# Gathering most of the last two tiles, and bringing block ids to the partitions by a transfer and a ScalarE copy

## What was changed

Tables 9, 2, 21, 4, 22, 7, 8 and 24 are gathered in tiles 14 and 15 (six turns each instead of four), and the blocks of the hot tables are cut anew: 40 blocks instead of 46. The ring of gathered rows becomes one list of ten groups of four tables. The ids of a block come as 16-bit integers, by a transfer that broadcasts them to 125 partitions (three buffers), and ScalarE copies them to PSUM as float32; the TensorE product is gone. Four hot tables are split into their parts later, without a detour of the high part through PSUM, and their loads and those of the tower's weights are issued later. In the windows of tiles 14 and 15 the turns and tower steps alternate, and half of the transfers of the last regrouping are issued from ScalarE's queue.

```diff
-STARTS = [[2, 4, 8, 12], [2, 6, 10, 14], [0, 3, 7, 11, 14], [0, 2, 5, 9, 13]]
+EVEN_A, EVEN_B = [0, 3, 7, 11], [0, 2, 5, 9, 13]
+ODD_A, ODD_B = [2, 4, 8, 12], [2, 6, 10]
 HOT = [9, 2, 21, 4, 22, 7, 8, 24, 12, 13]
-KIND = [0, 0, 1, 1, 2, 2, 2, 3, 3, 3]
+STARTS = [ODD_A, ODD_A, ODD_B, ODD_B, EVEN_A, EVEN_A, EVEN_A, [0, 2, 6, 10], EVEN_B, EVEN_B]
...
-EXTRA = {0: 1, 1: 1}
+EXTRA = {0: 1, 1: 1, 14: 2, 15: 2}
+GATHERS = [(t, g) for t in range(NT) for g in range(NGROUP + EXTRA.get(t, 0))]
+ROWS_RING = 10
...
-LOADED = [5, 6, 8, 4, 7, 9, 1, 0, 2, 3]
-RAW_AT = ["E0", "E1", "E2", "W2", "H1", "GR", "W1", "W2", "H1", "GR"]
+LOADED = [5, 6, 8, 4, 7, 9, 0, 1, 2, 3]
+RAW_AT = ["E0", "E1", "E2", "W2", "H1", "GR", "W2", "W1", "H1", "W1"]
...
+            if t >= NT - 2:
+                mixed = []
+                while turns:
+                    few = 2 if steps[1:] and steps[1][0] == "y" else 1
+                    mixed += turns[:1] + (steps[:few] if len(turns) > 1 else [])
+                    turns, steps = turns[1:], steps[few:] if len(turns) > 1 else steps
+                return mixed + steps + [("gram", t, 0), ("gram", t, 1)]
...
+            def spread_ids(p):          # SyncE
+                if p >= 3:
+                    sp.wait_ge(ids_shown, p - 2)
+                cols = len(PICKS[p][2]) * P
+                sp.dma_start(hot_idx[:, p % 3, 0:cols],
+                             hot_ids[p:p + 1, 0:cols].to_broadcast([HP, cols])).then_inc(hot_ids_in[p % 3], 16)
...
+            again = {5: 6, 6: 8, 7: 9}
             for k in range(NHOT):
-                if RAW_AT[k] in RAW_AT[:k]:
-                    sp.wait_ge(lo_ready, RAW_AT.index(RAW_AT[k]) + 1)
-                load_table(k)
+                if k not in again.values():
+                    load_table(k)
...
+                elif kind == "pick" and x + 3 < NPICK:
+                    spread_ids(x + 3)
+                    if x in again:
+                        k = again[x]
+                        sp.wait_ge(lo_ready, RAW_AT.index(RAW_AT[k]) + 1)
+                        load_table(k)
+                    if x == NHOT:
+                        load_weights()
...
+            for k, (t, g) in enumerate(GATHERS):          # GpSimd
+                slot = k % ROWS_RING
+                if k >= ROWS_RING:
+                    before = GATHERS[k - ROWS_RING]
+                    pool.wait_ge(feat_full, FEAT[("turn", before[0], before[1])] + 1)
+                for m in range(GROUP):
+                    nc.gpsimd.indirect_dma_start(
+                        rows[:, slot, m, :], None, tables[(COLD + HOT)[GROUP * g + m]],
+                        bass.IndirectOffsetOnAxis(ap=idx_all[:, k, m:m + 1], axis=0),
+                    ).then_inc(rows_in[slot], 16)
...
             def make_lo(k):          # VectorE
                 n = LOADED[k]
-                dve.wait_ge(hi_shown, k + 1)
+                if k < len(FIRST):
+                    dve.wait_ge(hi_shown, k + 1)
+                    hi = workP[0:HP, :, :].rearrange("p b n -> p (b n)")[:, 0:CUT[n] * P]
+                else:
+                    dve.wait_ge(hi_ready, k + 1)
+                    hi = hot_hi[n][:].bitcast(F32).rearrange("p c d -> p (c d)")
...
+            def show_ids(p):          # ScalarE
+                cols = len(PICKS[p][2]) * P
+                act.wait_ge(hot_ids_in[p % 3], 16 * (p // 3 + 1))
+                if p >= 2:
+                    act.wait_ge(onehot_ready, sum(len(PARTS[a]) for a in range(p - 1)))
+                nc.scalar.copy(idsP[0:HP, p % 2, 0:cols], hot_idx[:, p % 3, 0:cols]).then_inc(ids_shown, 1)
...
+                if step == ("gram", NT - 1, 1):
+                    c = len(CHUNKS) - 1
+                    for u in range(2):
+                        wait_work_copied(act, ("gram", NT - 1, u))
+                    write_products(act, c, range(2, Q))
+                    act.wait_ge(work_full, WORK[("hidden1", c - 1, 1)] + 1)
+                    read_pairs(act, c, range(2, 3))
...
-            def spread_ids(p):          # TensorE
-                if p >= 2:
-                    pe.wait_ge(onehot_ready, sum(len(PARTS[a]) for a in range(p - 1)))
-                cols = len(PICKS[p][2]) * P
-                nc.tensor.matmul(idsP[:, p % 2, 0:cols], identR[:, p:p + 1].to_broadcast([P, P]),
-                                 hot_idf[:, 0:cols],
-                                 start=True, stop=True).then_inc(spread_done, 1)
```

More of the change, by code:

```diff
@@ L46, in blocks @@
     for n in range(NHOT):
[L47 to L51, removed]
+        picked = [t for t in range(NT) if GROUP * EXTRA.get(t, 0) <= n]
+        for s, e in zip(STARTS[n], STARTS[n][1:] + [NT]):
+            tiles = sorted([t for t in picked if s <= t < e], key=lambda t: t % RING)
+            out.append((n, s, tiles))
+        assert sorted(t for b in out if b[0] == n for t in b[2]) == picked
     return out
@@ L59 @@
 NPICK = len(PICKS)
-assert [b[0] for b in FIRST] == LOADED[:len(FIRST)]
+assert [b[0] for b in PICKS[:NHOT]] == LOADED
 CHUNKS = [[2 * c, 2 * c + 1] for c in range(7)] + [[14], [15]]
@@ L97, in dlrm_tower @@
     F32R = mybir.dt.float32r
-    I32 = mybir.dt.int32
+    I16 = mybir.dt.int16
     U32 = mybir.dt.uint32
@@ L111, in sem @@
             return ctx.enter_context(nc.semaphore(name))
-        idx_all = sb("idx_all", [P, NT, NGATHER], U32)
-        rows = sb("rows", [P, 2, NGATHER, P])
+        idx_all = sb("idx_all", [P, len(GATHERS), GROUP], U32)
+        rows = sb("rows", [P, ROWS_RING, GROUP, P])
         hot_hi = [sb(f"hot_hi_{n}", [HP, CUT[n], P], F32R) for n in range(NHOT)]
         hot_lo = [sb(f"hot_lo_{n}", [HP, CUT[n], P], F32R) for n in range(NHOT)]
-        hot_idf = sb("hot_idf", [P, RING * P], F32R)
+        hot_idx = sb("hot_idx", [HP, 3, RING * P], I16)
         onehot = sb("onehot", [HP, 3, 4, RING * P], F32R)
@@ L149, in dlrm_tower @@
         ids_in = sem("ids_in")
-        hot_ids_in = sem("hot_ids_in")
+        hot_ids_in = [sem(f"hot_ids_in_{b}") for b in range(3)]
         table_in = [sem(f"table_in_{s}") for s in sorted(set(RAW_AT))]
@@ L161, in dlrm_tower @@
         lo_ready = sem("lo_ready")
-        rows_in = [[sem(f"rows_in_{s}_{g}") for g in range(NGATHER // GROUP)] for s in range(2)]
-        spread_done = sem("spread_done")
+        rows_in = [sem(f"rows_in_{s}") for s in range(ROWS_RING)]
+        ids_shown = sem("ids_shown")
         onehot_ready = sem("onehot_ready")
@@ L201, in window @@
             turns = [("turn", t, g) for g in range(NGROUP + EXTRA.get(t, 0))]
[L202 to L205, removed]
+            if t >= NT - 2:
[5 more added lines that the diff above has]
+                return mixed + steps + [("gram", t, 0), ("gram", t, 1)]
+            late = [x for x in steps if x[0] == "y"]
+            steps = [x for x in steps if x[0] != "y"]
+            middle = steps[-1:]
+            steps = steps[:-1]
             mixed = []
@@ L209, in window @@
                 turns, steps = turns[1:], steps[1:]
-            mixed += turns + steps if t < NT - 1 else steps + turns
-            return mixed + [("gram", t, 0)] + middle + [("gram", t, 1)] + late
+            return mixed + turns + steps + [("gram", t, 0)] + middle + [("gram", t, 1)] + late
         def prologue():
@@ L246, in dlrm_tower, with write_products, read_pairs @@
         block = ctx.enter_context(nc.Block())
+        def write_products(eng, c, strips):
+            n = G * len(CHUNKS[c])
+            lines = scratch[c % 2, 0:(NF + 1) * NF * Q * n].rearrange("(i j q g) -> q i j g", j=NF, q=Q, g=n)
+            for q in strips:
+                eng.dma_start(lines[q], gram[32 * q:32 * q + NF + 1, :, 0:n]).then_inc(gram_out, 16)
+        def read_pairs(eng, c, parts):
+            n = G * len(CHUNKS[c])
+            eng.wait_ge(gram_out, 16 * Q * (c + 1))
+            for kt in parts:
+                at = (kt * KI * (NF + 1) + 1) * Q * n
+                src = scratch[c % 2, at:at + KI * (NF + 1) * Q * n].rearrange("(i s x) -> i s x", i=KI, x=Q * n)
+                eng.dma_start(zT[0:K, kt, 0:Q * n], src[:, 0:SHIFTS, :]).then_inc(z_in, 16)
         @block.sync
         def _(sp):
+            def spread_ids(p):
[4 more added lines that the diff above has]
+                             hot_ids[p:p + 1, 0:cols].to_broadcast([HP, cols])).then_inc(hot_ids_in[p % 3], 16)
             sp.dma_start(idx_all[:], ids).then_inc(ids_in, 16)
-            sp.dma_start(hot_int, hot_ids).then_inc(hot_ids_in, 16)
+            for p in range(3):
+                spread_ids(p)
             def load_bottom(c):
@@ L271, in _, with load_weights @@
             load_bottom(1)
[L272 to L276, removed]
+            def load_weights():
+                sp.wait_ge(lo_ready, NHOT)
+                sp.dma_start(w1_sb[:], w1.rearrange("(c p) n -> p c n", p=P)).then_inc(weights_in, 16)
+                sp.dma_start(w2_sb[:], w2.rearrange("(c p) n -> p c n", p=P)).then_inc(weights_in, 16)
```

(57 more changed lines are left out.)

14 lines of the change are left out of this document (removed).

## What the kernel has to compute

```python
e = jnp.stack([tbl_0[ids[:, 0]], ..., tbl_25[ids[:, 25]]], axis=1)
all_emb = jnp.concatenate([bottom_output[:, None, :], e], axis=1)
gram = jnp.einsum('bfd,bgd->bfg', all_emb, all_emb)
z = gram[:, _TRIU_I, _TRIU_J]                     # 351 pairs
h = jnp.concatenate([z, bottom_output], axis=1)
h = jnp.maximum(h @ W_top1 + b_top1, 0.0)         # 479 -> 512
h = jnp.maximum(h @ W_top2 + b_top2, 0.0)         # 512 -> 256
y = h @ W_top3
```

## Where the time went without the edit

| | before |
|---|---|
| median of 3 runs | 415.55 us |
| profiled execution, its own time | 414.38 us |
| its span | 412.6 us |
| TensorE (PE) busy | 356.0 us (86%) |
| VectorE (DVE) busy | 236.7 us (57%) |
| ScalarE (ACT) busy | 140.4 us (34%) |
| GpSimd (POOL) busy | 250.4 us (61%) |

### Profiler output for the unedited kernel

The page is one execution under the profiler, slowest core; times in us unless marked ns, Lnnn a source line. Parts: engine busy times, 40 slices in busy tenths (PEclk is TensorE's granted clock), DMA queues, the critical chain, the costliest instruction groups (busy, mean ns, idle before and its releaser), DMA issues.

```text
span 412.6 us, 12834 instructions
## 1 busy us (share of the span) xinstructions
PE 356.0 (86%) x5830; PEld 308.3 (75%) x5830; DVE 236.7 (57%) x186; ACT 140.4 (34%) x244; POOL 250.4 (61%) x272
## 2 busy tenths in 40 slices
PE   0777469999999999999999999999999998398516
PEld 0777367988787878788888888998889897277515
DVE  4898539999455956487556954585456363011101
ACT  2657732142331415142524251425242414104100
POOL 6777777777777776767576767677767773000000
PEclk9999579999999999999999999999999999789958
DMA  7976441126122521253125312342234122421020
GB/s 202 239 189 178 138 126 53 52 68 157 54 65 60 137 77 46 64 129 91 44 70 118 94 48 65 88 131 56 65 89 130 53 59 53 97 36 31 3 56 2
DMA packets 44483, 36.21 MB, mean 88 GB/s; under 512 B 33203, under 2 KB 38397, under 8 KB 44429
## 3 DMA queue, kind: packets, MB, share of 16 engines
q1 hardware_dynamic: 35981, 18.07, 17.7%
q0 software_dynamic: 8448, 17.32, 15.3%
HBM read 29.17 MB, written 6.20 MB: 86 GB/s over the span
## 4 chain that ended last, share of the span: by engine, by line
PE 79%; DVE 9%; DMA 4%; issue 4%; SPq 2%; ACT 1%; DVEq 0%; ACTq 0%
PE featP L546 18%; PE featP L547 18%; PE workP L575 12%; PE workP L596 11%; PE workP L603 7%; PE featP L558 6%; DVE onehot L398 5%; PE workP L592 4%; DVE hot_lo L408 3%; PE idsP L519 2%; DMA scratch<-gram 2%; DMA zT<-scratch 1%; SPq L285 1%; DMA zT<-hot_ids 1%; SPq L292 1%
## 5 line engine op out<-in xcount | busy, mean ns | idle before, releaser
L327 POOL DMA_INDIRECT rows<-table,idx_all x264 | 249.6, 945 | 93.6 <-issue 76.6
L398 DVE TENSOR_TENSOR onehot<-idsP,rowid 125x1536 fp32r<-125x1536 f32 (+4 forms) x120 | 199.0, 1705 | 20.1 <-PE featP L547 18.5
L546 PE MATMUL featP<-onehot,hot_hi 125*128 125x512 f32 (+2 forms) x424 | 153.5, 370 | 8.9 <-DVE hot_lo L408 5.5
L547 PE MATMUL featP<-onehot,hot_lo 125*128 125x512 f32 (+2 forms) x424 | 149.2, 360 | 0.0
L546 PEld LDWEIGHTS featP<-onehot,hot_hi 125*128 125x128 f32 x424 | 82.8, 195 | 19.0 <-DVE hot_lo L408 6.0
L547 PEld LDWEIGHTS featP<-onehot,hot_lo 125*128 125x128 f32 x424 | 82.9, 195 | 7.8
L596 PE MATMUL workP<-zT,w_sb 126*128 126x256 f32 (+1 forms) x216 | 50.7, 373 | 15.0 <-DMA zT<-scratch 15.0
L575 PEld LDWEIGHTS workP<-embT 128*32 128x32 f32 x4096 | 44.5, 112 | 25.0 <-issue 22.6
L575 PE MATMUL workP<-embT 128*32 128x27 f32 x4096 | 52.3, 197 | 11.3 <-issue 7.5
L457 ACT COPY hotT<-featP 128x512 f32<-128x512 f32 (+3 forms) x52 | 23.8, 472 | 106.9 <-PE featP L547 106.9
L596 PEld LDWEIGHTS workP<-zT,w_sb 126*128 126x128 f32 x216 | 40.2, 204 | 20.5 <-DMA zT<-scratch 15.7
(11 more groups left out here) (29 smaller groups left out, 93.9 us busy)
## 6 DMA issues: line engine op xcount, KB each, us to landing
scratch<-gram SPq DMA_DIRECT2D x28, 189.0 KB
rows<-table,idx_all POOLq DMA_INDIRECT x264, 2.5
zT<-scratch SPq DMA_DIRECT2D x21, 126.0 KB
embT<-table SPq DMA_DIRECT2D x3, 560.0 KB
gram<-table SPq DMA_DIRECT2D x2, 560.0 KB
w_sb<-w SPq DMA_DIRECT2D x1, 1024.0 KB, 5.7
w_sb<-table SPq DMA_DIRECT2D x2, 448.0 KB
h1T<-table SPq DMA_DIRECT2D x2, 448.0 KB
```

Of the source, the lines that this page charges most:

```text
L327: nc.gpsimd.indirect_dma_start(rows[:, t % 2, f, :], None, tables[GATHERED[f]], bass.IndirectOffsetOnAxis(ap=idx_all[:, t, f:f + 1], axis= ...
L398: nc.vector.tensor_tensor(onehot[:, j % 3, 0:hi - lo, 0:cols], idsP[0:HP, p % 2, 0:cols].unsqueeze(1).to_broadcast([HP, hi - lo, cols]), r ...
L546: nc.tensor.matmul(acc, hot_hi[n][:, c, :], columns, start=c == 0, stop=False)
L547: last = nc.tensor.matmul(acc, hot_lo[n][:, c, :], columns, start=False, stop=c == CUT[n] - 1)
```

## Expected

TensorE was taken to bound the kernel to the end of tile 13, two dependent round trips through DRAM the end. The terms 24 - 2 - 2 + 2 + 3 = 25 us saved gave 390.5 us, range 384 to 398.

## Measured

The edit cost 10.9% of the run time.

The changed kernel takes 461.33 us (median of 4 runs, 458.27 to 465.74) against 415.63 us (415.39 to 416.17): a ratio of 1.109, 95% interval 1.1052 to 1.1128. It is 46 us slower where 25 us less were forecast.

What follows compares the result with a forecast made beforehand.

Steps and rivals of the forecast that it cites:

- 40 new copies of ids: On ScalarE: 40 added copies, on an engine busy 34%, so off the path and costing nothing.
- The rival: Ids late behind regrouping transfers: 34 later blocks wait 1 us each, 34 us against 25, 425 us; chance of slower 0.03.
- The prologue's 3 us: Prologue: four tables skip PSUM ahead of the first Gram products, gaining 3 us, partly lost where tables load later.
- The 24 us by tile 13: Up to tile 13's last product: fewer blocks, tile-picks and no id products on TensorE save 24 us.
- 17 us were forecast for the cut: TensorE blocks: five on tiles 14 and 15 give 11 us, table 24's 2.8, halved blocks of tables 9 and 2 about 3.5.
- 6.5 us had been set: TensorE's id products: 8 us, 2% of the chain; about 6.5 us saved where TensorE is the bound.
- The interleaved windows: Around the wait for chunk 6 near the end: the interleaved towers lose 2 us.
- Two queues for the last regrouping: Last round trip through DRAM: two issues on each queue instead of four save about 2 us.
- The gathers: GpSimd: 1.24 us each, 280 end near 350 us, about when tile 15 wants its rows; takes a little of the gain.

## Afterwards

### Why the prediction was wrong

**The main cause: SyncE issues the ids in program order behind the regroupings, and ScalarE's copies queue up behind the late ids.** The prediction called the 40 new copies of ids off the path, because ScalarE was busy for only 34% of the time. This is the step that failed: the busy share left out that the copies behind a waiting copy wait with it. In the changed kernel ScalarE stood 68.2 us before its copies of ids, in eight waits of up to 12.5 us, five of them (56.2 us) behind regroupings, the trips of Gram products through DRAM that SyncE runs; the copy of a finished block stood behind them, PSUM filled, and TensorE idled five times, 41.2 us in all. After each of these the granted clock was at the lower of its two levels for a while (ten products 0.43 us apart instead of 0.23 us after one of them), and TensorE was busy for 9.8 us more than with the ids issued by ScalarE, for the same instructions. With the same transfers issued from ScalarE's queue the kernel took 413.4 us instead of 461.3 us; with SyncE issuing them two blocks earlier 417.1 us. That is 44 to 48 us, the whole slowdown. That the order of ScalarE's own list, ids ahead of the finished block, was needed for the loss is read from the trace; no run put the copies the other way round.

**The rival was named but mis-sized, and given a chance of 3%.** It read that each of 34 later blocks waits 1 us for its ids, behind the regrouping transfers on the same queue, and gave 425 us. The trace of before had what was needed: from tile 13's Gram copy to the product on its regrouped values lay 12.4 us (347.45 to 359.85), SyncE sits in the regrouping for most of that, and five regroupings came out as stalls, 11.2 us of ScalarE's time each on average (56.2 / 5); the last 4.3 to 6.5 us of each wait were the transfer itself, after its issue. Three buffers look like a lead of three blocks; but ScalarE shows the ids two blocks ahead of the block it copies, so the real lead was one block, about 5 us (20 products of 0.23 us) against some 12 us. The question to ask was which program issues the transfer, and what stands ahead of it there.

**The prologue's 3 us came out with the product, and turned round with the transfer.** 3 us were forecast for tables that are split without a detour through PSUM, less what the later loads cost. With the product kept, tile 1's Gram copy (the last copy of a tile's Gram products out of PSUM) came 4.3 to 7.4 us earlier than before, and 3.1 to 4.2 us of that were left at tile 10; no run has the split alone, so how much is due to it is not shown. With the ids on ScalarE's queue the copy came 1.7 to 3.9 us earlier; in the change as it was 6.0 us later. There the fourth block's ids, issued by SyncE right behind the table loads, took 22.9 us to land, and these lie on the chain; from ScalarE's queue the same ids were issued 4.1 us later and had landed 6 us earlier.

**The 24 us by tile 13 were too much.** In the fastest kernel (395.4 us, with the transfer) tile 13's Gram copy came 17.8 us earlier than before (329.6 against 347.5 us), the 2.1 us from the prologue included. With the product kept, tile 14's window in the old order and table 24 in five blocks, tiles 10 to 13 took 50.0 us instead of 64.0 us (279.9 to 329.8 against 283.5 to 347.5): 14.0 us, where 17 us were forecast for the cut with table 24 in four blocks. For the id products 6.5 us had been set. With the tower moved behind the last Gram products, tiles 1 to 13 take 2.6 us less with the transfer than with the product (242.0 against 244.7 us), and the prologue takes 2.7 us of it back. In the two other pairs of traces they take 0.4 and 4.9 us more with the transfer; in both, the transfer's trace alone has the granted clock at half speed shortly before tile 13 (last section). End to end, transfer against product was -2.3, +5.4, +3.0 and -2.3 us in four pairs: no gain is shown.

**The interleaved windows cost two to six times the 2 us.** Turns and tower steps alternate in the last windows of the change. In tile 14's window one turn stood ahead of the wait for the trip of chunk 6 (tiles 12 and 13) through DRAM, and five turns with both Gram halves behind it. The order of before gave 4.5 us back with the transfer and 12.2 us with the product; the changed order alone made the kernel before 7.7 us slower. Why the first two differ so much is open. The mean granted clock goes with it: the median over the runs rose from 0.938 to 0.957 with the product, and only from 0.945 to 0.95 with the transfer. This is the second cause: with the stall cured but this order kept, the kernel was level with before (413.4 and 415.7 us).

**Two queues for the last regrouping were worth nothing, not 2 us.** 403.47 us with two, 403.51 us with one: the shorter issue was given back by a later landing.

**The gathers were right.** GpSimd kept 1.24 us for one, and no trace of a kernel with the cut puts a wait of TensorE down to gathered rows.

The forecast time was not far out of reach for these parts: with the ids issued from ScalarE's queue, tile 14's window in the old order, chunk 7's tower (that of tile 14) behind the last Gram products and table 24 in five blocks, the kernel takes 395.4 us, 0.950 of before, against a forecast of 390.5 us.

### What to carry to other kernels

A transfer that an engine will need soon must not be issued by a program that waits elsewhere: write down what stands ahead of it in that program, and count the lead from the consumer's place, not from the number of buffers. A low busy share does not make an operation harmless that may wait: the copies behind it, which free a bank, wait with it. To put it behind them is worth a try; no run here did. A small transfer that is due soon is better not issued into a queue right behind large loads: here it took 22.9 us to land. Ahead of a trip through DRAM do only what the trip needs, and keep the other work for the trip.

### What was not expected of the hardware

A Gram unit of 256 small products, spread over 3 us, shows gaps that the profile puts down to nothing ("issue") where no long products stand around it: 0.85 and 1.63 us in tile 14 with the ids on ScalarE's queue. In the kernel before, TensorE had no such gap between 92 and 345 us, where long products surround these units. That is part of what the cut did not bring.

The traces point to loading of the program, though no run changes it. The profile has a DMA queue of kind "instruction" (q8: 45 transfers of 16 KB in the changed kernel's execution). Of the 30 gaps of over 1.2 us between two products of Gram units after 70 us, in the traces of all 14 kernels, 29 begin within 1.2 us of the start of such a transfer and end 2.3 to 2.9 us after that start. For which engine a transfer brings instructions the trace does not say.

A gap can cost more than itself. Two kernels with the transfer on ScalarE's queue and 41 blocks have the same steps up to the end of tile 14. In one, TensorE stood 2.27 us in tile 13's Gram unit, and the granted clock fell to 0.50, the lower of its two levels (1.2 of 2.4 GHz), for 6.8 us; in the other no gap there was longer than 0.86 us and the clock stayed at 1.00. Their rows from 325 to 330 us, the former first:

```profile
325.00:330.00 5.00, 3.18 (x35) 2.68 (x36) 0.00 (x0) 0.52 (x1) 3.78 (x5) 0.58 0.22 56
```
```profile
325.00:330.00 5.00, 4.91 (x160) 4.00 (x159) 1.26 (x3) 0.32 (x2) 3.78 (x5) 1.00 0.20 56
```

From tile 10 to tile 13 the former took 55.0 us and the latter 50.0 us, as much as the differences argued over in several pairs above.

Splitting four writes between two queues made the last one land 4.0 us after its issue instead of 2.9 us; in nine traces with two queues it took 4.0 to 5.5 us, in three with one queue 2.5 to 2.9 us.
